# Four small moves in a four-layer transformer kernel: a rounding put ahead of its slot's other work, a second bank for the first batch's down products, a weight split put later, and the output's last addition moved from TensorE to GpSimd

## The chip, the cores and the metric

The kernel is one program on one core of a Trainium2 chip. The metric is the device time of one execution in microseconds (us); lower is better. TensorE is called PE in the profile, VectorE DVE, ScalarE ACT, GpSimd POOL, and the engine that issues the transfers SP. PEld are PE's weight loads, which overlap its matmuls.

## The reference

Eight batches of 512 tokens with 512 features pass four residual layers, all in float32:

```
x = x + layernorm(lightning_attention(layernorm(x)))   # 16 heads in 4 groups, chunks of 64, decay
x = x + layernorm(gated_ffn(layernorm(x)))             # silu(x Wg) * (x Wu), then Wd; 2048 wide, int weights scaled
x = x + layernorm(causal_softmax_attention(layernorm(x)))  # 32 heads of 16, 8 key heads
x = x + layernorm(thought_ffn(layernorm(x)))           # below

thought_ffn(x): t = layer_norm(x)[:, -1, :] @ agg_w + agg_b
                four times: t = t + gelu(layer_norm(t) @ d1_w) @ d2_w      (with biases)
                out = x + sigmoid(x @ gate_w + gate_b) * (t @ bc_w + bc_b)
                layer_norm(out)
```

Weights arrive in float32 or as integers.

## The kernel before, in words

A float32 product is made of three faster ones: each operand is split into a rounded high part and the remainder (low), and PE adds high x high, high x low and low x high into one PSUM bank. `halves` picks the two parts; `product` issues the three matmuls of each 128-row piece. The rounding to the high part is an ACT copy (`copy`, L1047 in every use), the remainder a subtraction, on DVE (`low`, L1334) or on POOL (L871, L981). Weights are split once, while batch 0 runs, by `first(label)`: ACT rounds, DVE subtracts, SP stores the halves to DRAM, and later batches load them from there. The label says after which step of batch 0 a piece of a weight is split; ("blk", g, 0) to ("blk", g, 3) lie in the attention of head group g.

The outer loop runs n = 0 to 8. For n < 8 it does the two first layers of batch n; in between, slot by slot, it does the softmax attention of batch c = n - 1. The feed-forward layer is 48 slots s = 12 q + i. Slots i = 0 to 7 are gate and up products of 128 hidden features each (DVE writes the gated result `hf` after each up product); slots i = 8 to 11 are the four down products t = 0 to 3 that use the four blocks of 128 hidden features m = 0 to 3 of this q. Each slot of PE issues the first half of its product, then a step of the softmax attention, then the second half, then further steps. A down product of token tile t sums over m; its first half reads m = 0, 1, its second m = 2, 3. For t = 0, PE waits for the low part `hT_lo` of each m. Block m = 3 of each q is finished by DVE only in the last up slot, so in slot i = 8 ACT rounds it (`hT_hi`, at the place of the lines below) and POOL subtracts (`hT_lo`, L981), while PE already runs the first half.

```
for i_ in steps[:1]:
    step(c, i_)
if n < NB and i in (2, 4, 6, 8):
    m = 4 * q + i // 2 - 1
    act.wait_ge(*h_f.need(n, m))
    copy(hT[0][:, m % IC, :], hf[:, m % 2, :]).then_inc(*h_hi.hit(n, m))
```

`step(c, i)` on ACT is the exponential of one quadrant of scores (L1199), with the copies that go with it (`q_pack`, `k_pack`, `yT`, `KT`). `down_bank(q, t)` names the PSUM bank of a down product: Y0, and for q = 3 Y0 and O in turn. In q < 3 bank O belongs to the softmax attention (`values`, L2169), which batch 0's loop doesn't have. DVE adds each finished down product to `y_acc` (`product_out`, L1625 for q = 0, L1628 else), and PE's `fill` waits for it before it writes the bank again.

In batch 0's attention DVE multiplies scores by decays (`scaled_scores`, L1454, result `pf`), ACT rounds pf, POOL subtracts (`pT_lo`), and PE multiplies. With each group go four weight splits; the third lies between `scaled_scores` 6 and 7. After them DVE makes `oT_lo` of the attention's output for two heads.

After the last batch the four row steps of the thought layer run on a few rows (3450 to 3788 us), and then the closing stage: 32 tiles of 128 tokens, k = 0 to 31. x3 (the third layer's output, `fin_x`) and the gate (`fin_z`) come by DMA, four tiles at a time, into a ring of three (`fin_in`, `FIN_RING`); a place is loaded again when its outputs are sent. For each tile: PE has broadcast the row (L2326); DVE multiplies the gate by it (`fin_gated`, L1879); ACT makes the normalized input (`fin_first`, L1305); PE adds the two with two matmuls by the identity (L2336, L2337, bank E0 or E1); DVE takes moments (L1861, L1866), subtracts the mean and multiplies by gamma (L1896); POOL makes the inverse deviation (`fin_rstds`, L1029 and L1031); DVE multiplies by it and adds beta (`fin_affine`, L1884) and takes moments again; POOL makes the second inverse deviation and the shift (L1040, L1042); ACT applies them (`fin_last`, L1313). Then PE adds x3 with two more matmuls by the identity (L2343, L2344, bank O or Y0), ACT copies the bank out (`fin_copy`), and SP sends it. Each engine walks through the tiles in its own order, with the later steps of older tiles behind the first steps of new ones.

Of the kernel before, what the change touches and what calls it, by code (L numbers as in the profile page):

```python
# [17 lines left out]
NT = S // P  # L18
# [76 lines left out]

FIN_RING, FIN_SKEW = 3, 3

# [176 lines left out]
def build(nc, x, raw_f, raw_i, gate_scale, up_scale, down_scale, rope1_tables, causal, identity_b,  # L274
# [8 lines left out]
    with ExitStack() as ctx:  # L283
# [9 lines left out]
        def count(name, *dims, step=1):  # L293
            return Count(sem("s_" + name), *dims, step=step)
# [114 lines left out]

        def down_bank(q, t):  # L410

            return YB[t % 2] if q == NQ - 1 else "Y0"

# [431 lines left out]
        def _(pool):  # L845
# [186 lines left out]

            for k in range(NF + 1):
                if k < NF:
                    fin_rstds(k, 0, eps_ffn)
                if k:
                    n = 4 + (k - 1) % 4
                    fin_rstds(k - 1, 1, eps)
                    pool.wait_ge(*fin_rstd[1].need(k - 1))
                    pool.tensor_tensor(var_eps[:, n:n + 1], moments[:, n, 0:1], rstd[:, n:n + 1], ALU.mult).then_inc(*ln_var.hit())  # L1040
                    pool.wait_ge(*ln_var.need())
                    pool.tensor_tensor(minus_shift[:, n:n + 1], var_eps[:, n:n + 1], minus_one[:, :], ALU.mult).then_inc(*fin_shift2.hit(k - 1))  # L1042

        @block.scalar
        def _(act):
# [171 lines left out]
            for n in range(NB + 1):  # L1217
# [28 lines left out]
                for s in range(SLOTS):  # L1246
                    q, i = divmod(s, 12)
                    steps = steps_at(s) if c >= 0 else []
                    for i_ in steps[:1]:
                        step(c, i_)  # L1250
                    if n < NB and i in (2, 4, 6, 8):
                        m = 4 * q + i // 2 - 1
                        act.wait_ge(*h_f.need(n, m))
                        copy(hT[0][:, m % IC, :], hf[:, m % 2, :]).then_inc(*h_hi.hit(n, m))
                    if c >= 0:
                        if s == PREPARE0 - 1:
# [57 lines left out]

            def fin_copy(k):
                act.wait_ge(*fin_back.need(k))
                copy(fin_place(k)[1], ps[OUT_BANKS[k % 2]][:, :]).then_inc(*fin_out.hit(k))

            act.wait_ge(fin_shift, 2)
            for k in range(3):  # L1320
                fin_first(k)
            for k in range(NF + FIN_SKEW + 1):
# [4 lines left out]
                if 0 <= k - FIN_SKEW - 1 < NF:  # L1327
                    fin_copy(k - FIN_SKEW - 1)


        @block.vector
        def _(dve):
# [146 lines left out]
            def blocks(n, g):  # L1479
# [25 lines left out]
                for k in (6, 7):  # L1505
                    scaled_scores(n, g, k)
                    if n == 0 and k == 6:
                        first(("blk", g, 2))
                for h in range(2):
# [91 lines left out]
            def product_out(n, s):  # L1601
# [17 lines left out]
                if i >= 8:  # L1619
                    t = i - 8  # L1620
                    dve.wait_ge(*down.need(n, q, t))
                    src = ps[down_bank(q, t)][:, :]
                    if q == 0:
# [276 lines left out]
        def _(pe):  # L1900
# [180 lines left out]
            def feed_forward(n, s, half):  # L2081
# [14 lines left out]
                else:  # L2096
                    t = i - 8
                    if half == 0:
                        if t == 0:
                            big_ready(n, BIG_D + q)  # L2100
                        fill(down_bank(q, t), down_acc.need(n, q, t))
                    for m in (2 * half, 2 * half + 1):
                        if t == 0:
                            pe.wait_ge(*h_lo.need(n, 4 * q + m))
                        last = product(ps[down_bank(q, t)][:, :], [(halves(hT, m, cols(t)), big_w(WB, m))], m == 0, m == IC - 1)
                    if half:
# [222 lines left out]
            for b in range(4):  # L2329
                fin_row(b)  # L2330
            for k in range(NF + FIN_SKEW):
                if k < NF:
                    pe.wait_ge(*fin_h_done.need(k))
                    pe.wait_ge(*fin_gated.need(k))
                    dst = fill(SUM_BANKS[k % 2], fin_scaled.need(k))
                    pe.matmul(dst[:, :], ident[:, :], fin_h[:, k % 4, :], start=True, stop=False)  # L2336
                    pe.matmul(dst[:, :], ident[:, :], fin_place(k)[1], start=False, stop=True).then_inc(*fin_sum.hit(k))  # L2337
                old = k - FIN_SKEW
                if 0 <= old < NF:
                    x3_, z = fin_place(old)  # L2340
                    pe.wait_ge(*fin_w.need(old))
                    dst = fill(OUT_BANKS[old % 2], fin_out.need(old))
                    pe.matmul(dst[:, :], ident[:, :], x3_, start=True, stop=False)  # L2343
                    pe.matmul(dst[:, :], ident[:, :], z, start=False, stop=True).then_inc(*fin_back.hit(old))  # L2344
                if k < NF and k % NT == NT - 1 and k // NT + 4 < NB:
                    fin_row(k // NT + 4)
# [112 lines left out]
```

## Time and profile before

| what | value |
|---|---|
| median of 3 runs | 3924.53 us (3923.69 to 3929.03) |
| the profiled execution, its own time | 3927.53 us |
| its span, first to last instruction | 3925.8 us |
| mean granted PE clock, as a share of full speed | 0.969 |
| PE busy in the span | 3638.2 us (93%) |
| DVE, ACT, POOL busy | 2531.6 (64%), 1507.4 (38%), 1457.6 (37%) us |

A row of a timeline is one stretch of instructions: start in us from the span's start, duration, engine, line, operation, output<-inputs, shape and number; in brackets the time for which the engine stood idle before it and the instruction that released it.

### The profile page before, as it was taken

To read this page: it belongs to the slowest core of one execution; us is meant where nothing else is said; L and a number is where in the kernel's file an instruction comes from. 1 tells how busy PE (TensorE), PEld (TensorE's weight loads), DVE (VectorE), ACT (ScalarE), POOL (GpSimd) and SP (SyncE) were. 2 spreads that over 40 slices of the span, in tenths; PEclk is the share of its full clock that TensorE was granted. 3 is DMA by queue.
4 is the path that set the end of the run, shared out by engine and by line. 5 is a ranking of instruction groups with operands and counts; after the bars stand their busy time and mean duration, and the time that the engine had idled before them with its cause. 6 is when DMAs were issued, how large, how long until landed. Compare 5 with 4: busy or idle time off the path is not lost.

```text
span 3925.8 us, 51225 instructions
## 1 busy us (share of the span) xinstructions
PE 3638.2 (93%) x18536; PEld 2672.0 (68%) x18536; DVE 2531.6 (64%) x4046; ACT 1507.4 (38%) x2349; POOL 1457.6 (37%) x1802
## 2 busy tenths in 40 slices
PE   7878899999999999999999999999999999977678
PEld 5756776687767886687767776687767776654323
DVE  6755677567764776567764776477665776466347
ACT  5423343434243434434243434344343434325114
POOL 3421452245323552245323552255223642222114
PEclk9989999999999999999999999999999999977789
DMA  6556543254324534354335443453325442332303
GB/s 250 174 196 246 210 144 146 87 211 171 139 92 161 193 119 145 107 215 140 130 108 192 162 145 108 157 181 140 140 87 204 158 149 76 118 121 87 118 29 143
DMA packets 173799, 579.00 MB, mean 147 GB/s; under 512 B 14727, under 2 KB 14983, under 8 KB 168174
## 3 DMA queue, kind: packets, MB, share of 16 engines
q1 hardware_dynamic: 169854, 568.38, 40.2%
q10 hardware_dynamic: 3696, 7.34, 0.5%
q8 instruction: 151, 2.47, 0.3%
q14 instruction: 98, 0.80, 0.1%
HBM read 490.21 MB, written 84.93 MB: 147 GB/s over the span
## 4 chain that ended last, share of the span: by engine, by line
PE 55%; DVE 22%; issue 10%; POOL 5%; ACT 4%; DMA 3%; SPq 0%; DVEq 0%; ACTq 0%; POOLq 0%
PE ps_P L1932 20%; PE ps_Y L1932 9%; PE ps_E L1932 6%; PE ps_O L1932 4%; PE ps_O L2169 4%; PE ps_T L2138 2%; PE ps_T L1932 2%; DVE roped L1392 2%; DVE pf L1454 2%; PE ps_E L2152 2%; DVE row_max L1597 2%; DVE ps_T L1590 2%; DVE stats L1358 1%; DVE roped L1386 1%; POOL hT_lo L981 1%
## 5 line engine op out<-in xcount | busy, mean ns | idle before, releaser
L1932 PE MATMUL ps_P<-XnT_hi,w_ring 128*128 128x512 f32 x3328 | 1073.9, 404 | 39.7 <-DVE hf L1617 10.0
L1932 PEld LDWEIGHTS ps_P<-XnT_hi,w_ring 128*128 128x128 f32 x3328 | 601.3, 190 | 210.0 <-issue 76.5
L1932 PE MATMUL ps_P<-XnT_lo,w_ring 128*128 128x512 f32 x1664 | 654.8, 393 | 0.0
L981 POOL TENSOR_TENSOR hT_lo<-hf,hT_hi 128x512 fp32r<-128x512 f32 x128 | 164.6, 1286 | 914.2 <-ACT hT_hi L1047 914.2
L1199 ACT ACTIVATE probs<-ps_E 128x1024 f32<-128x1024 f32 x320 | 328.5, 1026 | 438.3 <-PE ps_E L2152 437.4
L871 POOL TENSOR_TENSOR pT_lo<-pf,pT_hi 128x512 fp32r<-128x512 f32 x256 | 346.3, 1363 | 307.8 <-ACT pT_hi L1047 307.8
L1597 DVE TENSOR_REDUCE row_max<-ps_T 128x2 fp32r<-128x768 f32 (+3 forms) x448 | 400.1, 917 | 11.0
L1590 DVE TENSOR_TENSOR ps_T<-ps_T,mask 128x512 f32<-128x512 f32 (+1 forms) x320 | 188.3, 588 | 310.1 <-PE ps_T L2138 308.7
L1932 PE MATMUL ps_Y<-w_big,hT_hi 128*128 128x512 f32 x896 | 336.3, 419 | 33.1 <-POOL hT_lo L981 20.4
L1932 PEld LDWEIGHTS ps_P<-XnT_lo,w_ring 128*128 128x128 f32 x1664 | 315.2, 189 | 70.1
L882 POOL TENSOR_TENSOR sines<-swapped,sinT 128x512 f32<-128x512 f32 x160 | 225.2, 1407 | 172.0 <-ACT swapped L1047 166.1
L1047 ACT ACTIVATE pT_hi<-pf 128x512 fp32r<-128x512 f32 x256 | 161.5, 632 | 294.1 <-DVE pf L1454 293.8
L1047 ACT ACTIVATE swapped<-ps_P 64x512 f32<-64x512 f32 x320 | 189.7, 593 | 188.0 <-PE ps_P L1932 107.3
L1454 DVE TENSOR_TENSOR pf<-ps_T,dec 128x512 f32<-128x512 f32 x256 | 172.8, 688 | 119.1 <-POOL pT_lo L871 100.5
L1932 PEld LDWEIGHTS ps_Y<-w_big,hT_hi 128*128 128x128 f32 x896 | 169.9, 190 | 113.0 <-POOL hT_lo L981 31.2
L926 POOL TENSOR_SCALAR_AFFINE_SELECT probs<-probs 128x512 f32<-128x512 f32 x256 | 159.4, 637 | 223.3 <-ACT probs L1199 223.1
L2138 PE MATMUL ps_T<-KT,QT 64*128 64x256 f32 (+3 forms) x1024 | 166.1, 382 | 52.6 <-DVE row_max L1597 51.2
L1932 PE MATMUL ps_Y<-w_big,oT_hi 128*128 128x512 f32 x512 | 172.1, 397 | 11.7 <-DVE y_acc L1431 6.3
L1607 DVE SCALAR_TENSOR_TENSOR silu<-silu,ps_P 128x512 f32<-128x512 f32 x128 | 87.6, 684 | 140.9 <-ACT silu L1277 140.9
L1932 PE MATMUL ps_Y<-w_big,hT_lo 128*128 128x512 f32 x448 | 177.7, 397 | 0.0
L1386 DVE TENSOR_TENSOR roped<-ps_P,cosT 128x512 f32<-128x512 f32 x160 | 109.8, 686 | 104.9 <-ACT swapped L1047 104.8
L1392 DVE TENSOR_TENSOR roped<-roped,sines 128x512 f32<-128x512 f32 x160 | 158.4, 990 | 24.2 <-POOL sines L882 24.2
(330 smaller groups left out, 7331.4 us busy)
## 6 DMA issues: line engine op xcount, KB each, us to landing
w_ring<-split_dram SPq DMA_DIRECT2D x412, 512.0 KB, 3.4
w_big<-split_dram SPq DMA_DIRECT2D x64, 2048.0 KB, 7.6
dec<-decay SPq DMA_DIRECT2D x32, 1024.0 KB, 5.0
split_dram<-w_ring SPq DMA_DIRECT2D x58, 512.0 KB, 4.3
split_dram<-w_big SPq DMA_DIRECT2D x36, 512.0 KB, 4.4
wo1w<-split_dram SPq DMA_DIRECT2D x8, 2048.0 KB, 7.5
gatew<-split_dram SPq DMA_DIRECT2D x7, 2048.0 KB, 11.1
X<-raw_f SPq DMA_DIRECT2D x46, 256.0 KB, 4.2
```

Source lines behind the costliest of these rows:

```text
L871: pool.tensor_tensor(pT[1][:, k % 4, :], pf[:, k % 2, :], pT[0][:, k % 4, :].bitcast(F32), ALU.subtract).then_inc(*p_lo.hit(n, g, k))
L882: pool.tensor_tensor(sines[:, u % 2, :], swapped[:, u % 2, :], sinT[:, :], ALU.mult)\
L926: pool.affine_select(out=corner, in_=corner, compare_op=ALU.is_ge, fill=0.0, base=0, pattern=[[0, 4], [1, P]], channel_multiplier=-1).then ...
L981: pool.tensor_tensor(hT[1][:, m % IC, :], hf[:, m % 2, :], hT[0][:, m % IC, :].bitcast(F32), ALU.subtract).then_inc(*h_lo.hit(n, m))
L1047: return act.activation(out_, in_, ACT.Copy)
L1199: act.activation(dst[:, heads_of(ns), :].rearrange("p (b n) i -> p b n i", n=len(ns)), psE[:, :, :].rearrange("p b (n i) -> p b n i", n=le ...
L1392: dve.tensor_tensor(roped[:, u % 3, :], roped[:, u % 3, :], sines[:, u % 2, :], ALU.add)\
L1454: dve.tensor_tensor(out_, in_, table, ALU.mult).then_inc(*p_f.hit(n, g, pf_at(g, k)))
L1590: dve.tensor_tensor(corner.rearrange("p b n (k s) -> p b (n k) s", s=P) if nh == 1 else corner, corner.rearrange("p b n (k s) -> p b (n k) ...
L1597: last = dve.reduce_max(row_max[:, g % 2, block, heads_of(ns)].rearrange("p (b n) -> p b n", n=len(ns)), psT[:, :, at:at + len(ns) * w].re ...
L1932: last = pe.matmul(dst, stat[s_], mov[m_], start=first_ and k == 0, stop=last_ and k == n - 1, **kw)
L2138: last = pe.matmul(dst[q][:, at + m * w:at + (m + 1) * w], QT[rows_, g % 3, pair, cols(block)], KT[rows_, g % 3, 0:w], start=True, stop=True)
```

## The change

**One.** In ACT's loop over the slots the rounding of block m = 3 (i = 8) goes ahead of the slot's first attention step; those of i = 2, 4, 6 stay behind it. **Two.** For n = 0 all down products use banks Y0 and O in turn. **Three.** DVE's third weight split of each group in batch 0 goes behind `scaled_scores` 7. **Four.** In the closing stage PE's two matmuls L2343 and L2344 and ACT's copy go; POOL adds x3 to the tile in SBUF, two iterations behind the tile's first step, and this addition releases the output.

```
-            return YB[t % 2] if q == NQ - 1 else "Y0"
+            return YB[t % 2] if q == NQ - 1 or n == 0 else "Y0"
...
-            for k in range(NF + 1):
+            for k in range(NF + 2):
                 if k < NF:
                     fin_rstds(k, 0, eps_ffn)
-                if k:
+                if 1 <= k <= NF:
...
+                if k >= 2:
+
+                    x3_, z = fin_place(k - 2)
+                    pool.wait_ge(*fin_w.need(k - 2))
+                    pool.tensor_tensor(z, x3_, z, ALU.add).then_inc(*fin_out.hit(k - 2))
...
+                    if n < NB and i == 8:
+                        product_high()
+                    for i_ in steps[:1]:
+                        step(c, i_)
+                    if n < NB and i in (2, 4, 6):
+                        product_high()
...
-            def fin_copy(k):
-                act.wait_ge(*fin_back.need(k))
-                copy(fin_place(k)[1], ps[OUT_BANKS[k % 2]][:, :]).then_inc(*fin_out.hit(k))
...
                 for k in (6, 7):
                     scaled_scores(n, g, k)
-                    if n == 0 and k == 6:
-                        first(("blk", g, 2))
+                if n == 0:
+                    first(("blk", g, 2))
...
-                old = k - FIN_SKEW
-                if 0 <= old < NF:
-                    x3_, z = fin_place(old)
-                    pe.wait_ge(*fin_w.need(old))
-                    dst = fill(OUT_BANKS[old % 2], fin_out.need(old))
-                    pe.matmul(dst[:, :], ident[:, :], x3_, start=True, stop=False)
-                    pe.matmul(dst[:, :], ident[:, :], z, start=False, stop=True).then_inc(*fin_back.hit(old))
```

How the instructions stand on three engines. First ACT in slots 18 to 20 of n = 1 (KT belongs to slot 18; the rest, from the exponential to yT, is slot 20's first step), before:

```order
L1047 ACTIVATE KT<-ps_Y 128x512
L1199 ACTIVATE probs<-ps_E 128x2x512
L1047 ACTIVATE q_pack<-R_q 128x16x32
L1047 ACTIVATE k_pack<-R_k 128x16x16
L1047 ACTIVATE yT<-ps_O 128x512
L1047 ACTIVATE hT_hi<-hf 128x512
L1199 ACTIVATE probs<-ps_E 128x2x512 x2
```

The same place after the change:

```order
L1051 ACTIVATE KT<-ps_Y 128x512
L1051 ACTIVATE hT_hi<-hf 128x512
L1203 ACTIVATE probs<-ps_E 128x2x512
L1051 ACTIVATE q_pack<-R_q 128x16x32
L1051 ACTIVATE k_pack<-R_k 128x16x16
L1051 ACTIVATE yT<-ps_O 128x512
L1203 ACTIVATE probs<-ps_E 128x2x512 x2
```

The rounding hT_hi stood behind the exponential and three copies, and stands ahead of them. Next DVE in group 1 of batch 0, from the first split of the group to its oT_lo (pf are scaled scores, w_big<-X,w_big a split's subtraction), before:

```order
L1334 TENSOR_TENSOR w_big<-X,w_big 128x512 x2
L1454 TENSOR_TENSOR pf<-ps_T,dec 128x512
L1334 TENSOR_TENSOR w_big<-X,w_big 128x512
L1454 TENSOR_TENSOR pf<-ps_T,dec 128x512
L1334 TENSOR_TENSOR oT_lo<-ps_E,oT_hi 128x2x256 x2
L1334 TENSOR_TENSOR w_big<-X,w_big 128x512
L1454 TENSOR_TENSOR pf<-ps_T,dec 128x512 x2
```

The same place after:

```order
L1339 TENSOR_TENSOR w_big<-X,w_big 128x512 x2
L1459 TENSOR_TENSOR pf<-ps_T,dec 128x512 x2
L1339 TENSOR_TENSOR w_big<-X,w_big 128x512
L1339 TENSOR_TENSOR oT_lo<-ps_E,oT_hi 128x2x256 x2
L1339 TENSOR_TENSOR w_big<-X,w_big 128x512
L1459 TENSOR_TENSOR pf<-ps_T,dec 128x512 x2
```

The third subtraction has moved behind the last pf of the scores, and is now right ahead of oT_lo. Last POOL in the closing stage, one tile's round before:

```order
L1029 TENSOR_TENSOR var_eps<-moments,eps_ffn 128x1
L1031 TENSOR_TENSOR rstd<-var_eps,minus_half 128x1
L1029 TENSOR_TENSOR var_eps<-moments,eps 128x1
L1031 TENSOR_TENSOR rstd<-var_eps,minus_half 128x1
L1040 TENSOR_TENSOR var_eps<-moments,rstd 128x1
L1042 TENSOR_TENSOR minus_shift<-var_eps,minus_one 128x1
L1029 TENSOR_TENSOR var_eps<-moments,eps_ffn 128x1
```

And after, with the two additions that stand around the same round:

```order
L1046 TENSOR_TENSOR fin_z<-fin_x,fin_z 128x512
L1028 TENSOR_TENSOR var_eps<-moments,eps_ffn 128x1
L1030 TENSOR_TENSOR rstd<-var_eps,minus_half 128x1
L1028 TENSOR_TENSOR var_eps<-moments,eps 128x1
L1030 TENSOR_TENSOR rstd<-var_eps,minus_half 128x1
L1039 TENSOR_TENSOR var_eps<-moments,rstd 128x1
L1041 TENSOR_TENSOR minus_shift<-var_eps,minus_one 128x1
L1046 TENSOR_TENSOR fin_z<-fin_x,fin_z 128x512
```

Six small instructions on one column have become six and one on 512 columns.

## Rows read from the trace of the kernel before

**Rows 1.** Stretches of the span: busy us, count per engine, granted clock, DMA

```profile
443.00:3450.00 3007.00, 2920.85 (x15504) 2205.20 (x15502) 1980.67 (x3134) 1184.62 (x1840) 1196.66 (x1361) 1.00 0.40 144
...
3788.00:3926.00 138.00, 125.31 (x272) 51.61 (x270) 109.32 (x224) 61.29 (x92) 63.60 (x192) 0.96 0.33 122
```

**Rows 2.** Waits by engine: us in total, times, longest

```profile
PE ps_Y L1932 <- POOL hT_lo L981: 20.4, 25, 3.4
```

**Rows 3.** Timeline around slot 20, batch 2: start, us, engine, what

```profile
1139.57 0.74 DVE L1617 SCALAR_TENSOR_TENSOR hf<-ps_P,ughalf,silu 128x512 f32<-128x512 f32 x1
...
1140.67 1.02 ACT L1199 ACTIVATE probs<-ps_E 128x1024 f32<-128x1024 f32 x1 [2.65 <-PE ps_E L2152]
...
1142.90 0.63 ACT L1047 ACTIVATE hT_hi<-hf 128x512 fp32r<-128x512 f32 x1
...
1143.54 1.22 DVE L1597 TENSOR_REDUCE row_max<-ps_T 128x4 fp32r<-128x1024 f32 x1
1143.61 1.27 POOL L981 TENSOR_TENSOR hT_lo<-hf,hT_hi 128x512 fp32r<-128x512 f32 x1 [9.63 <-ACT hT_hi L1047]
...
1144.93 0.50 PE L1932 MATMUL ps_Y<-w_big,hT_hi 128*128 128x512 f32 x1 [1.15 <-POOL hT_lo L981]
...
1145.75 0.56 PE L2160 MATMUL ps_P<-identr,row_max 128*128 128x128 f32 x4
```

**Rows 4.** Timeline around slot 32, batch 2

```profile
1212.95 0.50 PE L1932 MATMUL ps_Y<-w_big,hT_hi 128*128 128x512 f32 x1
...
1215.36 0.51 PE L2152 MATMUL ps_E<-QT,KT 64*128 64x384 f32 x4
```

**Rows 5.** Timeline of PE, batch 0, down products of slots 8 to 11

```profile
281.28 0.51 PE L1932 MATMUL ps_Y<-w_big,hT_hi 128*128 128x512 f32 x1 [0.78 <-DVE y_acc L1625]
...
285.06 0.50 PE L1932 MATMUL ps_Y<-w_big,hT_hi 128*128 128x512 f32 x1 [0.78 <-DVE y_acc L1625]
...
287.94 0.62 PE L1932 MATMUL ps_P<-XnT_hi,w_ring 128*128 128x512 f32 x2
```

**Rows 6.** Timeline of batch 0, group 2, the last score products

```profile
156.60 1.40 DVE L1334 TENSOR_TENSOR w_big<-X,w_big 128x512 fp32r<-128x512 f32 x1 [1.28 <-ACT w_big L1069]
...
158.53 1.27 DVE L1334 TENSOR_TENSOR oT_lo<-ps_E,oT_hi 128x512 fp32r<-128x512 f32 x2
...
158.66 0.39 PE L1932 MATMUL ps_T<-qT_hi,kv_hi 128*128 128x256 f32 x1 [2.24 <-DVE pf L1454]
```

**Rows 7.** Chain of the closing stage: start, us, what

```profile
3819.19 2.00 DMA out<-fin_z
...
3821.63 7.94 DMA fin_z<-gate_dram
...
3892.72 0.86 PE ps_O L2343 x2
```

**Rows 8.** Timeline of POOL in the closing stage

```profile
3805.52 0.19 POOL L1029 TENSOR_TENSOR var_eps<-moments,eps_ffn 128x1 f32<-128x1 f32 x1 [1.04 <-DVE moments L1866]
...
3911.38 0.19 POOL L1029 TENSOR_TENSOR var_eps<-moments,eps_ffn 128x1 f32<-128x1 f32 x1 [1.15 <-DVE moments L1866]
3911.65 0.55 POOL L1031 TENSOR_TENSOR rstd<-var_eps,minus_half 128x1 f32<-128x1 f32 x1
...
3912.43 1.03 POOL L1031 TENSOR_TENSOR rstd<-var_eps,minus_half 128x1 f32<-128x1 f32 x1
...
3913.81 0.19 POOL L1042 TENSOR_TENSOR minus_shift<-var_eps,minus_one 128x1 f32<-128x1 f32 x1
3914.81 0.19 POOL L1029 TENSOR_TENSOR var_eps<-moments,eps_ffn 128x1 f32<-128x1 f32 x1 [0.81 <-DVE moments L1866]
```

**Rows 9.** Timeline of DVE in the closing stage

```profile
3912.30 0.75 DVE L1884 SCALAR_TENSOR_TENSOR y<-y,rstd,y_acc 128x512 f32<-128x512 f32 x1 [0.22 <-POOL rstd L1031]
```

**Rows 10.** Groups by line: busy us, mean ns, idle before

```profile
L864 POOL TENSOR_TENSOR xr<-xr,y 128x512 f32<-128x512 f32 x32 | 41.3, 1289 | 7.9 <-DVE y L1364 7.9
```

**Rows 11.** All instructions of L882: duration ns min/median/max

```profile
L882 POOL TENSOR_TENSOR sines<-swapped,sinT x160: 1272/1302/1856, 27.7 to 3157.8; 128x512 f32<-128x512 f32 x160
```

More of the change, by code:

```diff
@@ L94 @@
 PHASES += [("post", 0, "T"), ("post", 0, "bc")]
-FIN_RING, FIN_SKEW = 3, 3
+FIN_RING = 3
 SLOTS = 12 * NQ
@@ L408, in build, with down_bank @@
         FB = TB + EB
-        def down_bank(q, t):
-            return YB[t % 2] if q == NQ - 1 else "Y0"
+        def down_bank(n, q, t):
+            return YB[t % 2] if q == NQ - 1 or n == 0 else "Y0"
         def keys_bank(n, g):
@@ L570, in build @@
         fin_moments, fin_rstd = ([Count(s_[k].sem, NF, after=NB * NT) for k in ("xa", "pa")] for s_ in (ln_moments, ln_rstd))
-        fin_back = count("fin_back", NF)
         fin_shift2 = count("fin_shift2", NF)
-        BC_BANKS, SUM_BANKS, OUT_BANKS = ("P0", "P1", "T0", "T1"), ("E0", "E1"), ("O", "Y0")
+        BC_BANKS, SUM_BANKS = ("P0", "P1", "T0", "T1"), ("E0", "E1")
         def fin_place(k):
@@ L1248, in _, with product_high @@
                     steps = steps_at(s) if c >= 0 else []
-                    for i_ in steps[:1]:
-                        step(c, i_)
-                    if n < NB and i in (2, 4, 6, 8):
+                    def product_high():
                         m = 4 * q + i // 2 - 1
@@ L1321, in _ @@
                 fin_first(k)
-            for k in range(NF + FIN_SKEW + 1):
+            for k in range(NF + 2):
                 if k + 3 < NF:
@@ L1326, in _ @@
                     fin_last(k - 2)
-                if 0 <= k - FIN_SKEW - 1 < NF:
-                    fin_copy(k - FIN_SKEW - 1)
         @block.vector
@@ L1621, in product_out @@
                     dve.wait_ge(*down.need(n, q, t))
-                    src = ps[down_bank(q, t)][:, :]
+                    src = ps[down_bank(n, q, t)][:, :]
                     if q == 0:
@@ L2100, in feed_forward @@
                             big_ready(n, BIG_D + q)
-                        fill(down_bank(q, t), down_acc.need(n, q, t))
+                        fill(down_bank(n, q, t), down_acc.need(n, q, t))
                     for m in (2 * half, 2 * half + 1):
@@ L2104, in feed_forward @@
                             pe.wait_ge(*h_lo.need(n, 4 * q + m))
-                        last = product(ps[down_bank(q, t)][:, :], [(halves(hT, m, cols(t)), big_w(WB, m))], m == 0, m == IC - 1)
+                        last = product(ps[down_bank(n, q, t)][:, :], [(halves(hT, m, cols(t)), big_w(WB, m))], m == 0, m == IC - 1)
                     if half:
@@ L2330, in _ @@
                 fin_row(b)
[L2331 to L2337, printed above, removed]
-                old = k - FIN_SKEW
-                if 0 <= old < NF:
-                    x3_, z = fin_place(old)
-                    pe.wait_ge(*fin_w.need(old))
-                    dst = fill(OUT_BANKS[old % 2], fin_out.need(old))
-                    pe.matmul(dst[:, :], ident[:, :], x3_, start=True, stop=False)
-                    pe.matmul(dst[:, :], ident[:, :], z, start=False, stop=True).then_inc(*fin_back.hit(old))
-                if k < NF and k % NT == NT - 1 and k // NT + 4 < NB:
+            for k in range(NF):
+                pe.wait_ge(*fin_h_done.need(k))
+                pe.wait_ge(*fin_gated.need(k))
+                dst = fill(SUM_BANKS[k % 2], fin_scaled.need(k))
+                pe.matmul(dst[:, :], ident[:, :], fin_h[:, k % 4, :], start=True, stop=False)
+                pe.matmul(dst[:, :], ident[:, :], fin_place(k)[1], start=False, stop=True).then_inc(*fin_sum.hit(k))
+                if k % NT == NT - 1 and k // NT + 4 < NB:
                     fin_row(k // NT + 4)
```

## The prediction

> **What bounds the kernel now.** I read the busy time by stretches first. From 443 to 3450 us, where seven of the eight batches run, PE is busy 2920.85 of 3007 us at full clock [rows 1], so a PE wait taken out there shortens the run by about its length, if no other wait ends right behind it. In the closing stage PE is busy 125.31 of 138 us, DVE 109.32 and POOL 63.60 [rows 1]: there PE leads now, and DVE is close behind. Then I read PE's waits by what released them; the one that the first edit touches is hT_lo with 20.4 us in 25 waits [rows 2]. The timelines show where these and the other waits lie and what ends next. Last, the chain of the closing stage: PE's passes of 0.86 us each, and between them transfers of the gate, such as the one of 7.94 us (one of three) [rows 7].
>
> **One: the rounding at the slot's head.** In slot 20 hf is ready at 1139.57 + 0.74 = 1140.31. ACT first waits 2.65 us for PE's scores, then does the exponential (from 1140.67) and the copies, and rounds at 1142.90; POOL subtracts for 1.27 us from 1143.61, and PE has stood idle 1.15 us when it goes on at 1144.93 [rows 3]. After the change ACT rounds in its own wait, 1140.35 to 1140.98, POOL is done by 1142.4, and PE asks at 1144.93 - 1.15 = 1143.78: the wait is gone. What is late next is DVE's row_max, which ends at 1143.54 + 1.22 = 1144.76, and PE's transposition of it, now at 1145.75 [rows 3], can't start before; so the slot gains 0.75 to 0.95, not 1.15. The price is that the exponential starts at 1141.0 and not 1140.67, 0.3 us later; nobody stands behind it in this slot but ACT itself, which catches up because the rounding no longer lies behind it.
>
> In slot 32 a half of a down product takes 1215.36 - 1212.95 = 2.41 us [rows 4]. Undisturbed, twelve matmuls take 287.94 - 285.06 = 2.88 [rows 5], a half 1.44: 0.97 lost, of which I take 0.8, since the switch back from the attention's step costs a little also without a wait. Slot 8 has no step yet that makes the rounding late, and slots 36 on have none that delays it; both at nothing, covered by an ACT that has nothing else to do there. All of n = 1 to 7 repeats this: 7 x (0.75 + 0.8) = 11 us. Bounds: nothing, if the next waits take all of it, and 7 x (1.15 + 0.97) = 15. **-11.**
>
> **Two: the second bank.** In batch 0 one down product starts 285.06 - 281.28 = 3.78 us after the other, with 0.78 idle for y_acc; the last of the four, with no such wait behind it, takes 2.88 [rows 5]. The difference is 0.90, and the head of the product after a pause runs slower too; I take 1.0. With two banks in turn PE waits for the product before last, whose y_acc is long done. Three such waits for each of q = 0 to 2, nine in all, each of 0.78 us (two are in [rows 5]): 9 x 1.0 = 9 us. Bounds: nothing, if the weight pieces that batch 0 splits in the meantime come late instead, and 13, if the low-clock stretches that follow two of the pauses go too. DVE's additions keep their order; no engine gets work. **-9.**
>
> **Three: the split put later.** In group 2 of batch 0 DVE subtracts a weight piece for 1.40 us from 156.60, and PE waits 2.24 us for the pf behind it, until 158.66 [rows 6]; the three other groups show the same 2.24. That wait goes. But the split is now ahead of oT_lo, which starts at 158.53 today: the split can't start before 156.60, since ACT releases it then, so it ends at 158.00 and oT_lo starts about 0.5 earlier, and the value products that need it start 0.5 to 0.8 earlier. I take 0.75 a group, 3 us, between nothing (oT_lo as late as now) and 4 x 2.24 = 9 (PE needs oT_lo later than I think). **-3.**
>
> **Four: the addition on POOL.** PE loses two of four passes of 0.86 [rows 7] a tile, ACT its copy. Now a tile takes 3914.81 - 3911.38 = 3.43 us [rows 8], which is four passes. POOL gets one addition of 128 x 512. Its nearest row is the same operation and form in SBUF, 1.289 us [rows 10]. POOL's round without it, from the first var_eps to the end of the shift: 3913.81 + 0.19 - 3911.38 = 2.62 us, or 0.48 less if the second power takes 0.55, as the first does, and not 1.03 [rows 8]. Why 1.03: DVE's affine, which reads two SBUF operands, starts at 3912.30, as soon as the first power releases it, and runs to 3913.05 [rows 9]; POOL's power at 3912.43 ends as late as 3913.46. When DVE waits for POOL, this order repeats in every tile, and with the addition DVE will wait for POOL. So a round is 2.62 + 1.29 and two gaps of 0.07 between instructions = 4.05 us, above PE's two passes (1.72, or 3.44 at the lower clock) and DVE's work, which fits into today's 3.43: POOL becomes the bound.
>
> The Trainium skill, page "SBUF — State Buffer", section "Who interferes with whom", says the same of such a pair: a DVE instruction with two SBUF inputs contends with a GpSimd instruction that reads SBUF, and whoever is first holds the port for the whole instruction. Here the trace agrees with 1.03 against 0.55 us.
>
> The transfers: 28 tiles from the fourth to the last took 3914.81 - 3805.52 = 109.3 us [rows 8], 13 more than 28 x 3.43, which is mostly waiting for loads into the ring. Today the fourth output leaves at 3819.19, and the load of its place starts 2.4 us later and takes 7.94 [rows 7]. At 4.05 a tile POOL ends the fourth output at 3805.8 + 2 x 4.05 + 2.62 + 1.3 = 3817.8, and its place is loaded by 3828.2. ACT waits for that load ahead of the last step of the eighth tile, which POOL adds in its tenth round, behind that round's small instructions: at 3805.8 + 6 x 4.05 + 2.62 = 3832.7. With two ACT operations between, the load is hidden, by some 3 us. So after: the fourth round starts at 3805.8 (the first additions come before it), the last at 3805.8 + 28 x 4.05 = 3919.2, against 3914.81, and its tail is as long as now. **+4.** Bounds: at 3.57 a round (2.62 - 0.48 + 1.43) the last starts at 3905.8, -9; an addition of 1.86 us, POOL's longest of this form elsewhere [rows 11], 28 x 4.62 = 129.4, +20.
>
> **Sum:** -11 - 9 - 3 + 4 = -19. Against the profiled execution, 3927.53, that is 3908.5; this execution stood 3.0 above the median of the runs (and 1.7 above its own span), so I forecast **3905.5 us** for the median.
>
> **The rivals.** *A, POOL isn't held by DVE.* If the affine and the power slip past each other, as in the rounds of today's trace where POOL waits for DVE, a round is 3.57 us and edit four gains 9: 3892.5. Against it: the round that shows DVE waiting for POOL has the 1.03 [rows 8, 9]. Chance 0.13. *B, the addition is slower:* at 1.6 us a round is 0.31 longer, 3914; at 1.86, 3921.5. For it: POOL's multiplication on as many columns goes up to 1.86, and its median of 1.30 [rows 11] comes from stretches with DVE idle or on PSUM as well; against it: DVE's only instruction of this stage with two SBUF operands is the affine, and the power lies beside that. 0.08.
>
> *C, edit one is taken back.* row_max already sets the end of slot 20; if slot 32's next wait, for y_acc, does the same, half of the 11 is gone, 3911; all of it, 3916.5. 0.15. *D, edit three gives its whole 2.24 a group:* 3899.5. 0.06. *E, slower.* The addition needs ACT's fin_w of a tile whose shift POOL made one round before. If that chain (the shift, ACT's step, and what stands ahead of it in ACT's queue, the wait for a load among it) is longer than a round, POOL stands in order, the first power of the next tile is late, and DVE and PE behind it. The gains of the other edits, 23 us, plus 8 for a measurable loss are 31 us over 28 tiles: a round would have to be 1.1 us longer than today's mean of 3.90, so 5.0 us or more, to end at 3932.5 or above. For it speaks only that each wait here now lies on one engine; against it, that one ACT operation lies between the shift and fin_w, where a round has 4 us. 0.04. *The change does nothing* in the batches, since other waits stood behind each of those removed, and edit four costs 4: 3928; I count 0.02 for it.
>
> A rule against edit four stands in the Trainium skill, page "Perfetto Trace Analysis", section "Optimizing GPSIMD Operations": prefer implementations on other engines where possible. By it the stage loses, as in my sum, since POOL's 1.29 us stands against two hidden passes; how much, the page doesn't say.
>
> **The numbers.** The forecast holds 0.52 of the chance, 3899 to 3912 by itself. The range 3891 to 3918 takes in A, C and D and leaves out E, the last of B and what lies below. 0.2% of this time, 7.85 us, is about what a measurement can tell from no change: faster than 3916.7 has 0.85 (the forecast, A, D, most of C, some of B), within 3916.7 to 3932.4 0.10, slower 0.05.
>
> **What would show it.** hT_lo among PE's waits falls from 20.4 to about 8; the nine waits for y_acc in batch 0 are gone; PE's wait for pf in batch 0 is shorter by 2.24 a group, with a new one for oT_lo. In the closing stage POOL is busy without a pause, a tile comes every 4.05 us, every second power takes 1.03, and ACT doesn't wait for the gate's loads. I am wrong if a tile takes under 3.8 or over 4.3 us, if the addition is longer than 1.4, or if waits for row_max and y_acc grow by what hT_lo loses.

## The result, and the profile after

The changed kernel takes 3884.55 us in the median of four runs (3883.27 to 3889.31), the one before 3924.52 (3923.69 to 3929.03): a ratio of 0.9898, 95% interval 0.9881 to 0.9915. That is 40 us less where 19 were forecast, and 6.5 us below the range. The profiled execution took 3883.30 us, with a span of 3881.6. Line numbers of the changed kernel differ by a few: L1932 is L1937, L981 is L980, L1031 is L1030.

Cutting both spans at the same five events shows where the time went. The events are the first and the last writing of hf in batch 0, the first in batch 1, the last in batch 7, and POOL's first var_eps of the closing stage; each is a start in the timelines of DVE and POOL.

| stage, us | before | after | difference |
|---|---|---|---|
| batch 0, attention, up to its first hf | 245.81 | 240.63 | -5.2 |
| batch 0, feed-forward | 151.44 | 139.16 | -12.3 |
| up to batch 1's first hf | 215.49 | 215.78 | +0.3 |
| batches 1 to 7, first to last hf | 2819.13 | 2802.93 | -16.2 |
| row steps | 363.67 | 359.80 | -3.9 |
| closing stage | 130.25 | 123.25 | -7.0 |

The row steps have no changed instruction. In them the clock stood at its lower level for 163.8 us before and 153.6 after; in the other kernels of this study the same stage took 360.4 to 365.6 us. So I put some 4 of the 44 us between the two spans down to the clock and to no edit.

PE's waits of the changed kernel (us in total, times, longest):

```profile
PE ps_Y L1937 <- POOL hT_lo L980: 8.7, 11, 3.6
...
PE ps_E L1937 <- DVE oT_lo L1339: 6.6, 4, 1.7
```

hT_lo is down from 20.4 us [rows 2], to what was forecast ("about 8"), and a wait for oT_lo has appeared, as forecast too. PE's wait for pf went from 19.4 us in 46 times to 10.3 in 41. Slot 20 of the same batch, which answers to [rows 3]:

```profile
1118.94 1.22 DVE L1602 TENSOR_REDUCE row_max<-ps_T 128x2 fp32r<-128x1024 f32 x1
...
1120.08 0.75 DVE L1622 SCALAR_TENSOR_TENSOR hf<-ps_P,ughalf,silu 128x512 f32<-128x512 f32 x1
...
1120.87 0.63 ACT L1051 ACTIVATE hT_hi<-hf 128x512 fp32r<-128x512 f32 x1 [2.33 <-DVE hf L1622]
...
1121.58 1.29 POOL L980 TENSOR_TENSOR hT_lo<-hf,hT_hi 128x512 fp32r<-128x512 f32 x1 [7.09 <-ACT hT_hi L1051]
...
1123.35 0.19 PEld L1937 LDWEIGHTS ps_Y<-w_big,hT_hi 128*128 128x128 f32 x1
...
1124.06 1.23 DVE L1602 TENSOR_REDUCE row_max<-ps_T 128x4 fp32r<-128x1024 f32 x1
...
1124.85 0.56 PE L2165 MATMUL ps_P<-identr,row_max 128*128 128x128 f32 x4
```

ACT rounds in its wait for the scores, hT_lo is done at 1122.87, and PE starts the second half at 1123.35 without a pause. From the start of hf to the transposition L2165 it is 1124.85 - 1120.08 = 4.77 us, where it was 1145.75 - 1139.57 = 6.18 [rows 3]. And L2165 starts *before* the row_max at 1124.06 ends (1125.29): the one it reads is an older one, that of 1118.94. Slot 32, against 2.41 us in [rows 4], has 1.59:

```profile
1192.13 0.50 PE L1937 MATMUL ps_Y<-w_big,hT_hi 128*128 128x512 f32 x1
...
1193.72 0.50 PE L2157 MATMUL ps_E<-QT,KT 64*128 64x384 f32 x4
```

The down products of batch 0 follow each other in 2.73 and 2.72 us, where 3.78 stood in [rows 5]:

```profile
268.76 0.40 PE L1937 MATMUL ps_O<-w_big,hT_hi 128*128 128x512 f32 x1
...
271.49 0.39 PE L1937 MATMUL ps_Y<-w_big,hT_hi 128*128 128x512 f32 x1
...
274.21 0.39 PE L1937 MATMUL ps_O<-w_big,hT_hi 128*128 128x512 f32 x1
```

Group 2 of batch 0, against [rows 6]:

```profile
153.07 1.29 POOL L870 TENSOR_TENSOR pT_lo<-pf,pT_hi 128x512 fp32r<-128x512 f32 x1 [2.62 <-ACT pT_hi L1051]
...
153.48 1.43 DVE L1339 TENSOR_TENSOR w_big<-X,w_big 128x512 fp32r<-128x512 f32 x1 [0.68 <-ACT w_big L1073]
...
154.83 1.27 DVE L1339 TENSOR_TENSOR oT_lo<-ps_E,oT_hi 128x512 fp32r<-128x512 f32 x2
...
155.08 1.28 POOL L870 TENSOR_TENSOR pT_lo<-pf,pT_hi 128x512 fp32r<-128x512 f32 x1 [0.72 <-ACT pT_hi L1051]
...
155.66 0.47 PE L1937 MATMUL ps_E<-pT_hi,v_hi 128*128 128x512 f32 x1 [1.64 <-DVE oT_lo L1339]
...
156.03 0.88 DVE L1339 TENSOR_TENSOR w_big<-X,w_big 128x512 fp32r<-128x512 f32 x1
```

The third split still takes 1.43 us, and PE now waits 1.64 for oT_lo behind it. But the fourth split, at 156.03, takes 0.88; it took 1.43 before too, beside POOL's pT_lo. A split with no POOL instruction beside it takes 0.68. Both splits here end 0.55 us after the subtraction that POOL had started before them: 153.48 + 1.43 = 154.91 after 153.07 + 1.29 = 154.36, and 156.91 after 156.36. So do all 22 such splits in the traces of the two kernels. DVE, whose split reads two operands in SBUF, is held here by POOL.

The closing stage has two paces. This is a round of the first, POOL and DVE's affine (L1889):

```profile
3795.04 0.19 POOL L1028 TENSOR_TENSOR var_eps<-moments,eps_ffn 128x1 f32<-128x1 f32 x1
...
3796.09 0.55 POOL L1030 TENSOR_TENSOR rstd<-var_eps,minus_half 128x1 f32<-128x1 f32 x1
3796.09 0.74 DVE L1889 SCALAR_TENSOR_TENSOR fin_z<-fin_z,rstd,y_acc 128x512 f32<-128x512 f32 x1
...
3797.12 1.27 POOL L1046 TENSOR_TENSOR fin_z<-fin_x,fin_z 128x512 f32<-128x512 f32 x1
...
3798.35 0.19 POOL L1028 TENSOR_TENSOR var_eps<-moments,eps_ffn 128x1 f32<-128x1 f32 x1
```

3798.35 - 3795.04 = 3.31 us a tile, the second power 0.55. The affine starts with it, not ahead of it. Then, at the 14th round, ACT, POOL and DVE:

```profile
3804.15 0.81 ACT L1316 ACTIVATE fin_h<-fin_x,pd_shift,pd_rstd 128x512 f32<-128x512 f32 x1 [6.07 <-DMA fin_z<-gate_dram]
...
3805.75 1.27 POOL L1046 TENSOR_TENSOR fin_z<-fin_x,fin_z 128x512 f32<-128x512 f32 x1 [1.94 <-ACT fin_z L1324]
...
3809.40 0.19 POOL L1041 TENSOR_TENSOR minus_shift<-var_eps,minus_one 128x1 f32<-128x1 f32 x1
3809.54 1.27 POOL L1046 TENSOR_TENSOR fin_z<-fin_x,fin_z 128x512 f32<-128x512 f32 x1
...
3810.77 0.19 POOL L1028 TENSOR_TENSOR var_eps<-moments,eps_ffn 128x1 f32<-128x1 f32 x1
...
3811.69 0.75 DVE L1889 SCALAR_TENSOR_TENSOR fin_z<-fin_z,rstd,y_acc 128x512 f32<-128x512 f32 x1 [0.37 <-POOL rstd L1030]
3811.82 1.03 POOL L1030 TENSOR_TENSOR rstd<-var_eps,minus_half 128x1 f32<-128x1 f32 x1
...
3814.56 0.19 POOL L1028 TENSOR_TENSOR var_eps<-moments,eps_ffn 128x1 f32<-128x1 f32 x1
```

ACT has stood 6.07 us for the load of a gate, ahead of a step that POOL's addition needs; POOL stands 1.94 for it. From then on DVE waits for the first power in each round (0.37), its affine starts 0.13 us ahead of the second power, that power takes 1.03, and a round takes 3814.56 - 3810.77 = 3.79 us, to the end. The addition itself takes 1.27 us in either pace.

The gain of the stage lies in its load waits and not in its rounds. From the fourth to the last first power, 28 rounds, it is 103.05 us, where it was 109.29. The rounds by themselves, eleven of 3.32 us and 17 of 3.79, are 101 us, 5 more than 28 of the 3.43 before; the waits for loads in them went from some 13 us to 2. The outputs leave earlier: the load into the first place that comes free is issued 22.6 us after the stage's first var_eps, where it was 26.1.

### The profile page after: what moved, and what is told of

The parts are those of the page before. It is cut to its first block, busy times and chain, and to the rows that moved or that the text cites. A ratio compares the mean times of both kernels' runs of the same rounds, so it can differ in the third digit from the quotient of the medians.

```text
span 3881.6 us, 50937 instructions
## 1 busy us (share of the span) xinstructions
PE 3567.7 (92%) x18408; PEld 2641.9 (68%) x18408; DVE 2526.7 (65%) x4046; ACT 1490.6 (38%) x2317; POOL 1497.3 (39%) x1834
## 4 chain that ended last, share of the span: by engine, by line
PE 58%; DVE 22%; issue 8%; POOL 6%; ACT 3%; DMA 3%; SPq 0%; DVEq 0%; ACTq 0%; POOLq 0%
PE ps_P L1937 21%; PE ps_Y L1937 9%; PE ps_E L1937 6%; PE ps_O L1937 4%; PE ps_O L2174 4%; PE ps_T L2143 3%; PE ps_T L1937 3%; PE ps_E L2157 2%; DVE roped L1397 2%; DVE pf L1459 2%; DVE row_max L1602 2%; DVE ps_T L1595 2%; DVE stats L1363 1%; DVE roped L1391 1%; POOL X L863 1%
## 5 line engine op out<-in xcount | busy, mean ns | idle before, releaser
L1937 PE MATMUL ps_P<-XnT_hi,w_ring 128*128 128x512 f32 x3328 | 1071.9, 403 | 41.6 <-DVE hf L1622 12.9
L1937 PEld LDWEIGHTS ps_P<-XnT_hi,w_ring 128*128 128x128 f32 x3328 | 601.0, 190 | 210.6 <-issue 74.2
L1937 PE MATMUL ps_P<-XnT_lo,w_ring 128*128 128x512 f32 x1664 | 654.3, 393 | 0.0
L980 POOL TENSOR_TENSOR hT_lo<-hf,hT_hi 128x512 fp32r<-128x512 f32 x128 | 164.6, 1286 | 873.7 <-ACT hT_hi L1051 873.7
L1937 PEld LDWEIGHTS ps_P<-XnT_lo,w_ring 128*128 128x128 f32 x1664 | 314.8, 189 | 69.9
L1937 PE MATMUL ps_Y<-w_big,hT_hi 128*128 128x512 f32 x848 | 313.3, 415 | 14.4 <-POOL hT_lo L980 8.7
L1937 PEld LDWEIGHTS ps_Y<-w_big,hT_hi 128*128 128x128 f32 x848 | 159.2, 188 | 82.9 <-issue 17.1
L1937 PE MATMUL ps_Y<-w_big,oT_hi 128*128 128x512 f32 x512 | 171.8, 396 | 12.0 <-DVE y_acc L1436 6.3
L2143 PEld LDWEIGHTS ps_T<-KT,QT 64*128 64x128 f32 x1024 | 84.2, 191 | 129.6 <-DVE row_max L1602 80.9
```

The source lines that it names most:

```text
L980: pool.tensor_tensor(hT[1][:, m % IC, :], hf[:, m % 2, :], hT[0][:, m % IC, :].bitcast(F32), ALU.subtract).then_inc(*h_lo.hit(n, m))
L1937: last = pe.matmul(dst, stat[s_], mov[m_], start=first_ and k == 0, stop=last_ and k == n - 1, **kw)
L2143: last = pe.matmul(dst[q][:, at + m * w:at + (m + 1) * w], QT[rows_, g % 3, pair, cols(block)], KT[rows_, g % 3, 0:w], start=True, stop=True)
```

## The experiments

Each timed run stands against runs of the kernel before on the same chip, whose median was 3925.23 in the first group of four, 3922.96 in the second of three and 3926.14 in the last of four.

**Each edit alone.** The kernel before with one edit of the diff shown ahead.

> Edit one alone, against the kernel before. Theory of the prediction: DVE's row_max caps slot 20, so each of the seven batches gains 0.75 + 0.8 and the run is 11 us shorter. Theory read from the changed kernel's trace: the cap isn't there (the row_max that PE transposes in slot 20 is an older one), each batch gains its whole loss of 1.3 + 0.85 and some 0.15 more, and the run is 15 to 17 us shorter.

Edit one alone: 3911.05 us, ratio 0.9966 (0.9953 to 0.9978), 14 us less. Batches 1 to 7 took 2802.88 us from the first hf to the last, the same as with all edits; in the four kernels without edit one they took 2817.72 to 2819.13. PE's wait for hT_lo fell from 20.4 us and 25 times [rows 2] to this, which is what batch 0 and slot 8 of the seven batches leave:

```profile
PE ps_Y L1938 <- POOL hT_lo L981: 7.9, 11, 2.8
```

> Edit two alone. Theory of the prediction: nine waits of 1.0 us, 9 us shorter. Theory read from the trace: the same nine, and 2 to 4 us of TensorE time at its lower clock besides, 11 to 13 us shorter; the part from the clock may fall otherwise, since what ran before differs from the changed kernel.

Edit two alone: 3914.22, ratio 0.9972 (0.9960 to 0.9983), 11 us less. Batch 0's feed-forward went from 151.44 to 138.17; with edits one, three or four alone, which don't touch it, it took 149.1 to 149.6. So 11 are the edit's, and the other 2 belong to that one execution of the kernel before, whose clock was at its lower level for 17.1 us in that stage and in these four for 10.2. What is left at the two lines that took the bank waits (L1628 and L1625 had 7.1 us in 13 times and 5.5 us in 10 before) is nine waits and 7.0 us less:

```profile
PE ps_Y L1932 <- DVE y_acc L1625: 3.2, 7, 0.5
...
PE ps_Y L1932 <- DVE y_acc L1628: 2.4, 7, 0.3
```

The starts of the four down products are 3.93, 2.73 and 2.72 us apart for each of q = 0 to 2. With edit one alone they are 4.87, 3.81 and 3.82 for q = 1, much the same for q = 2, but 4.87, 5.39 and 3.79 for q = 0: the granted clock is 0.68 in the interval of 5.39, behind the wait of 0.78 for y_acc, and 1.00 there with edit two. All nine together give 10.9 us, 1.6 of them that stretch of lower clock.

> Edit three alone. Theory of the prediction: 0.75 us a group, 3 us shorter. Theory read from the trace: 1.3 to 2 a group, since the fourth split no longer runs beside POOL's subtraction either (0.88 us in the changed kernel, 1.43 in the one before), 5 us shorter at the end of batch 0's attention.

Edit three alone: 3919.91, ratio 0.9987 (0.9979 to 0.9996), 5 us less. DVE's oT_lo of a group starts so long after that of the group before (us):

| kernel | groups 0 to 1 | 1 to 2 | 2 to 3 | granted clock |
|---|---|---|---|---|
| before | 42.45 | 43.79 | 43.79 | 1.00, 0.96, 0.96 |
| edit three alone | 41.62 | 41.58 | 41.61 | 1.00, 1.00, 1.00 |

At full clock a group gives 0.83 to 0.87 us. The other two give 2.2, since in each a stretch of 3.4 us at the lower clock, which began 0.8 and 1.4 us behind PE's wait of 2.24 for pf, is gone. Together it is 5.2 us, as in the medians. All four kernels without edit three have the two stretches, and all nine with it have none.

> Edit four alone. Theory of the prediction: a round of 4.05 us on POOL from the first addition on, 4 us longer. Theory read from the trace: two paces. Until a wait for the gate's load holds ACT, the round is DVE's 3.32, with a power of 0.55; behind it 3.8 with a power of 1.03; together 6 to 8 us shorter. A rival: the changed kernel's gain in the closing stage came from where TensorE's clock fell, and alone the edit is within 3 us of the kernel before.

Edit four alone: 3919.00, ratio 0.9982 (0.9973 to 0.9991), 6 us less; its closing stage took 121.82 us, 8.4 less than before, with rounds of 3.32 up to the thirteenth and of 3.80 after the fourteenth, in which POOL waits 0.31 us. The four medians add up to 14 + 11 + 5 + 6 = 36 or 37 of the 40 us: within what these runs can tell, the edits don't disturb each other.

**What makes the second pace.** Beta in PSUM, in the changed kernel; bank O is free there since the additions have left PE:

```
+            dve.tensor_copy(ps["O"][:, :], bet)
             for k in range(NF + 2):
...
-  dve.scalar_tensor_tensor(z, z, rstd[:, n:n + 1], bet, ALU.mult, ALU.add)
+  dve.scalar_tensor_tensor(z, z, rstd[:, n:n + 1], ps["O"][:, :], ALU.mult, ALU.add)
```

> The changed kernel, with beta copied once to PSUM bank O, so that DVE's affine reads one operand from SBUF instead of two. If the second power takes 1.03 us because the affine holds it, all powers take 0.55, the round stays near 3.32 us behind the load wait too, and the closing stage is 17 x 0.48 = 8 us shorter than in the changed kernel: about 3876. If the 1.03 comes from something else (DVE starting at that moment, whatever it reads), the round stays 3.8 and the time within 2 us of the changed kernel's.

3876.19 us, ratio to the kernel before 0.9878 (0.9863 to 0.9893). The closing stage took 113.74 us instead of 123.25. Late in it, behind the load waits:

```profile
3826.77 0.18 POOL L1028 TENSOR_TENSOR var_eps<-moments,eps_ffn 128x1 f32<-128x1 f32 x1
...
3827.71 0.74 DVE L1890 SCALAR_TENSOR_TENSOR fin_z<-fin_z,rstd,ps_O 128x512 f32<-128x512 f32 x1
3827.81 0.55 POOL L1030 TENSOR_TENSOR rstd<-var_eps,minus_half 128x1 f32<-128x1 f32 x1
...
3830.08 0.19 POOL L1028 TENSOR_TENSOR var_eps<-moments,eps_ffn 128x1 f32<-128x1 f32 x1
```

DVE's affine starts 0.10 us ahead of the second power, as in the second pace, but the power takes 0.55 and the round 3.31 us. All 64 powers of the stage took 0.55; of the changed kernel's 64, 18 took 1.02 or 1.03.

ACT's two steps in the other order, in the changed kernel:

```
             for k in range(NF + 2):
-                if k + 3 < NF:
-                    fin_first(k + 3)
                 if 0 <= k - 2 < NF:
                     fin_last(k - 2)
+                if k + 3 < NF:
+                    fin_first(k + 3)
```

> The changed kernel, with ACT's fin_last ahead of fin_first in each round, so that the wait for the gate's load doesn't hold the step that POOL's addition needs. If the slower pace is set off by that wait alone and keeps itself up after it, POOL never pauses, the round stays 3.32 to the end, powers take 0.55, and the closing stage is 17 x 0.48 + 2 = 10 us shorter: about 3874. If the pace changes for another reason (the clock, the broadcast row), the round still goes to 3.8 at about tile 14 and only the 2 us pause goes: about 3882.

3878.89 us, ratio 0.9885 (0.9869 to 0.9902); closing stage 113.78 us. POOL's addition never waited for ACT, though ACT still waited about 1 us for each load, and the affine stays behind the power to the 30th round:

```profile
3842.79 0.19 POOL L1028 TENSOR_TENSOR var_eps<-moments,eps_ffn 128x1 f32<-128x1 f32 x1
...
3843.84 0.55 POOL L1030 TENSOR_TENSOR rstd<-var_eps,minus_half 128x1 f32<-128x1 f32 x1
3843.88 0.74 DVE L1889 SCALAR_TENSOR_TENSOR fin_z<-fin_z,rstd,y_acc 128x512 f32<-128x512 f32 x1
...
3846.11 0.20 POOL L1028 TENSOR_TENSOR var_eps<-moments,eps_ffn 128x1 f32<-128x1 f32 x1
```

A round is 3.32 us and the power 0.55, with beta in SBUF. Only in the last two rounds, in which DVE has no gate left to multiply ahead of its affine, does the affine start first, by 0.13 us, and the power take 1.03. So the slow pace needs both: two SBUF operands on DVE, and an event that puts the affine first.

> Both changes of the two runs before this one. If each by itself keeps the round at 3.32, both together give no more than the better, about 3874; if the load wait costs its 2 us beside the pace, this is 2 us below the run with beta in PSUM alone.

3877.00 us, ratio 0.9879 (0.9865 to 0.9894); closing stage 112.57 us. No more than either alone, within what these runs can tell.

**One delay, with beta in SBUF and in PSUM.** The kernel with ACT's order turned, and the one that has beta in PSUM besides, each with one more addition on POOL whose result nobody uses:

```
             for k in range(NF + 2):
+                if k == 4:
+                    pool.tensor_tensor(xn[:, 0, :], xn[:, 0, :], xn[:, 1, :], ALU.add)
```

> The kernel with fin_last ahead of fin_first, and one more addition of 128 x 512 on POOL at the head of the fifth round, whose result nobody uses. If one delay is enough to turn the order of affine and power round for good, the 27 rounds that follow take 3.8 instead of 3.32 us: 1.3 + 27 x 0.48 = 14 us longer than without it, about 3893. If the pace recovers, 1.3 us longer, about 3880.

3891.73 us, ratio 0.9912 (0.9897 to 0.9927). The closing stage took 127.41 us, 13.6 more than without the addition; the medians stand 12.8 apart, or 10 if each is set against its own group's kernel before. The addition is the first row here:

```profile
3775.96 1.28 POOL L1034 TENSOR_TENSOR xn<-xn 128x512 f32<-128x512 f32 x1
...
3778.12 0.75 DVE L1891 SCALAR_TENSOR_TENSOR fin_z<-fin_z,rstd,y_acc 128x512 f32<-128x512 f32 x1 [0.99 <-POOL rstd L1030]
...
3778.25 1.03 POOL L1030 TENSOR_TENSOR rstd<-var_eps,minus_half 128x1 f32<-128x1 f32 x1
...
3780.99 0.20 POOL L1028 TENSOR_TENSOR var_eps<-moments,eps_ffn 128x1 f32<-128x1 f32 x1
...
3784.80 0.19 POOL L1028 TENSOR_TENSOR var_eps<-moments,eps_ffn 128x1 f32<-128x1 f32 x1
```

One instruction of 1.28 us has turned the order, the power takes 1.03, and all rounds from there to the end take 3.79 to 3.81 us.

> The same addition in the kernel that has fin_last ahead and beta in PSUM. The affine can't hold the power there, so the delay costs itself alone: 1.3 us above the kernel without it, about 3878, rounds of 3.32 before and behind it. If the pace depends on the order of the two whatever the affine reads, about 3891.

3877.67 us, ratio 0.9876 (0.9859 to 0.9892), 0.7 more than without the addition, which these runs can't tell from nothing. The closing stage took 114.74 us, 2.2 more; 0.8 of that is a wait of POOL four rounds later, where the clock was at its lower level and PE's two passes took 2.07 and 1.92 us, not 1.08 and 1.02:

```profile
3774.83 1.28 POOL L1034 TENSOR_TENSOR xn<-xn 128x512 f32<-128x512 f32 x1
...
3776.99 0.75 DVE L1892 SCALAR_TENSOR_TENSOR fin_z<-fin_z,rstd,ps_O 128x512 f32<-128x512 f32 x1 [0.85 <-POOL rstd L1030]
...
3777.12 0.55 POOL L1030 TENSOR_TENSOR rstd<-var_eps,minus_half 128x1 f32<-128x1 f32 x1
...
3779.39 0.19 POOL L1028 TENSOR_TENSOR var_eps<-moments,eps_ffn 128x1 f32<-128x1 f32 x1
...
3782.71 0.19 POOL L1028 TENSOR_TENSOR var_eps<-moments,eps_ffn 128x1 f32<-128x1 f32 x1
```

Right behind the addition the affine starts first here too, by 0.13 us; the power takes 0.55 all the same, and the next round is 3.32 us again.

**oT_lo ahead of the third split.**

```
-                if n == 0:
-                    first(("blk", g, 2))
                 for h in range(2):
                     dve.wait_ge(*o_hi.need(n, g, h))
...
                 if n == 0:
+                    first(("blk", g, 2))
                     first(("blk", g, 3))
```

> The changed kernel with DVE's oT_lo ahead of the third split of each group in batch 0 (third and fourth split then follow each other). PE's new wait of 1.64 us for oT_lo, four times, is gone, if it is the split that makes oT_lo late: up to 6 us shorter than the changed kernel, about 3879. If the wait only moves on, to the pf of the last two score products that now stand behind two splits, within 2 us of it.

3892.61 us, ratio 0.9915 (0.9901 to 0.9930): some 7 us *more* than the changed kernel by the two ratios, whose intervals overlap. The traces show the loss in its place. DVE in group 2:

```profile
158.09 1.29 DVE L1339 TENSOR_TENSOR oT_lo<-ps_E,oT_hi 128x512 fp32r<-128x512 f32 x2 [1.16 <-ACT oT_hi L1051]
159.30 2.35 DVE L1339 TENSOR_TENSOR w_big<-X,w_big 128x512 fp32r<-128x512 f32 x2
161.57 1.27 DVE L1459 TENSOR_TENSOR pf<-ps_T,dec 128x512 f32<-128x512 f32 x2
```

PE's wait for oT_lo fell from 1.64 to 0.79 us there, but the last two pf start 161.57 - 158.09 = 3.48 us after oT_lo; in the changed kernel it is 156.83 - 154.83 = 2.00. They now stand behind two splits of 2.35 us together, and the next group behind them: from oT_lo to oT_lo it is 43.01 to 43.09 us, at full clock, where edit three has 41.6, and attention of batch 0 took 248.40 us, where the kernels with edit three as it was took 240.63 to 243.13. The first of the two splits takes 1.75 us, since POOL's subtraction starts 0.09 us ahead of it; it ends 0.55 after that, as the others do. The second branch of the expectation had the mechanism and not the size. The closing stage, 123.45 us, turned to the slow pace four rounds earlier than the changed kernel's, without a wait of POOL that the profile lists: in the eleventh round the affine started at 3804.21, 0.03 us ahead of the power, which took 1.12.

> All together: beta in PSUM, fin_last ahead of fin_first, oT_lo ahead of the third split. If the gains add, 8 us from the closing stage and what the run with oT_lo first gives: 3871 to 3877.

3880.08 us, ratio 0.9883 (0.9868 to 0.9898). The gain in the closing stage (112.74 us) and the loss in batch 0 (248.56 us) both show up. The best kernels of the study are those with beta in PSUM and edit three as it was, 3876 to 3877 us.

## Why the prediction was wrong, step by step

Forecast: -11 - 9 - 3 + 4 = -19. Measured with each edit alone: -14, -11, -5, -6. Of the 21 us between forecast and result, 10 lie in edit four, 3, 2 and 2 in the others, and 4 in what the four medians leave of the whole.

**Edit four failed in sign.** The step that fell is "So a round is 2.62 + 1.29 and two gaps of 0.07 between instructions = 4.05 us", with what it rested on, "this order repeats in every tile, and with the addition DVE will wait for POOL". Two things were wrong in it. First, the 2.62 contains the 1.03, and I took the order that makes it for granted. I read it from the last two of the 32 rounds. In the 29 rounds ahead of them, in the same trace, the second power took 0.55: there DVE multiplies a gate (L1879) ahead of its affine, and so the power starts first:

```profile
3908.57 0.68 DVE L1879 TENSOR_TENSOR y<-ps_T,y 128x512 f32<-128x512 f32 x1
...
3909.00 0.55 POOL L1031 TENSOR_TENSOR rstd<-var_eps,minus_half 128x1 f32<-128x1 f32 x1
...
3909.16 0.74 DVE L1884 SCALAR_TENSOR_TENSOR y<-y,rstd,y_acc 128x512 f32<-128x512 f32 x1
```

Rounds in which the power leads cost POOL 3.31 us with the addition, no more than DVE's 3.32; DVE does not wait, nothing puts the affine first, and the first thirteen rounds run so. The second order, which I took for the only one, is a state that one delay sets off (the run with the added delay) and that lasts. Second, even in that state the round is 3.79 and not 4.05: the addition depends on nothing that POOL has just done, so it starts at 3809.54, before the shift's row has ended (3809.40 + 0.19), and the next var_eps starts before the addition's has. My gaps of 0.07 were those of dependent instructions; here, with an independent one, the gap is about -0.05, and the addition takes 1.27. For the 28 rounds from the fourth to the last I had 113.4 us; at 3.79 they are 106.1, with eleven of them at 3.32 they are 101, and a load wait of 2 makes the measured 103.05. Rival A had a round without the hold, as 3.57, and would have given -9 for the edit; I gave it 0.13 and took as evidence against it a round of the old trace in which DVE waited, when the question was whether it would, and 29 rounds of the same trace spoke for it.

That the hold comes from the affine's second operand in SBUF was argued from two rows and is now shown: the same start of the affine lengthens the power when beta is in SBUF and leaves it at 0.55 when beta is in PSUM. The Trainium skill, page "SBUF — State Buffer", section "Who interferes with whom", says that a DVE instruction with at most one SBUF input, outside the two-port modes, doesn't contend with GpSimd, and the runs with beta in PSUM agree with it. The rule of the Trainium skill in the same section, that issue order decides who blocks, is the part that I should have applied. The traces agree with it where the affine came first (power 1.03) and where POOL's subtraction came ahead of a split (1.43 for 0.68), but not where the power came first: DVE's affine took 0.74 us beside it, unlengthened.

The transfers were judged half rightly. ACT did wait for loads, up to 6.07 us, and I had them hidden "by some 3 us" at a round of 4.05; at 3.32 one came 2 us too late, once, at the place in ACT's queue that I had named, ahead of fin_last. Rival E had the mechanism, POOL standing in order for fin_w, at a far smaller size.

**Edit one was right in mechanism and short by 3 to 5 us.** The term 0.75 for slot 20 was mis-sized. "DVE's row_max, which ends at 1143.54 + 1.22 = 1144.76, and PE's transposition of it, now at 1145.75 [rows 3], can't start before" is false: the row_max tile has two buffers, and the one in that slot belongs to the next group, as the changed kernel's rows show. Slot 20 gave 1.41 from hf to L2165, slot 32 gave 2.41 - 1.59 = 0.82, and seven batches 16.2 us.

**Edit two was right and short by 2.** An interval lost 0.94 to 1.10 us, where the forecast had 1.0, some 9.3 in the nine; another 1.6 is the stretch of lower clock behind one of the waits, which I had put into the bound of 13 and not into the term.

**Edit three was right about the new wait, and short by 2.** A group at full clock gave 0.83 to 0.87 us, where the forecast had 0.75. What I left out are two stretches at the lower clock behind the old waits, which gave 1.35 each. Part of the 0.85 may be the fourth split, which I had not in the sum: now only its first 0.33 us lie beside POOL's subtraction, and it takes 0.88 us in all four groups, where it took 1.41 to 1.43; how much of that reaches PE no run shows. My split of 1.40 [rows 6] was a held one as well.

**The range.** Its lower end took one term at its bound and left the other three at their values. All four were short on the same side, so the sum fell out of the range, although each median alone lay inside its term's bound (-15, -13, -9, -9).

## What to carry to other kernels

Where an instruction of one engine can hold one of another, as here, a loop can have two steady paces, and which one it keeps is set by who starts first in a round; a duration read from rounds at one pace can't be put into the sum of the other. Before a round is taken as the pattern, count how many are like it: the last ones of a loop lack the work of the next tile. Look for the event that turns the order (here a load wait in front of a step that the slower engine needs) and either move it or take the second SBUF operand away. Before a wait is named as a cap, check which buffer of the tile it is. And a wait can be worth more than its length: in batch 0, three stretches at the lower clock went with the waits, at 1.35 to 1.6 us each.

## What was not expected of the hardware

One addition of 1.28 us cost 13.6 us of the closing stage when beta lay in SBUF, and 2.2 us when it lay in PSUM: in the first case the delay did not heal in the 28 rounds that followed, since each round handed the order on to the next. The hold works in both directions. DVE's affine with two SBUF operands lengthened POOL's power from 0.55 to 1.03 us, and POOL's subtraction lengthened DVE's split from 0.68 to as much as 1.75 us, always to 0.55 us behind its own end.
